# Log1p polynomial accumulated in SBUF instead of PSUM, with an earlier start of the next projection, in a four-layer image kernel

## The edit

The tile q of the polynomial is no longer a view of the projection's PSUM banks but of the SBUF tiles dB, which the following stage uses. With the banks free once ScalarE has read them, TensorE's next projection waits for ScalarE's Relu of the previous pass and no longer for VectorE's last operation of that pass.

```diff
-                self.l0_steps(passes, xw, dtw, (hs, hc), (dA, Bs))
+                self.l0_steps(passes, xw, dtw, (hs, hc), (dA, Bs), dB)
...
-    def l0_steps(self, passes, xw, dtw, ebufs, rbufs):
+    def l0_steps(self, passes, xw, dtw, ebufs, rbufs, qb):
...
                     for t in range(DT):
                         if i:
-                            pe.wait_ge(sp_out, DT * (i - 1) + t + 1)
+                            pe.wait_ge(sp_in, 3 * (DT * (i - 1) + t) + 2)
...
-                    q = [PS[:, 4 + 2 * t:6 + 2 * t, :].rearrange("p a f -> p (a f)")[:, 0:p.L] for t in range(DT)]
+                    q = [qb[t][:, 0:p.L] for t in range(DT)]
```

## What the kernel has to compute

```python
def _ssm(x, xw, dtw, dtb, Al, Dv, g, be):
    xd = jnp.einsum('bdl,kd->blk', x, xw)
    dts = xd[..., :R_DT]
    Bs = xd[..., R_DT:R_DT + n]
    Cs = xd[..., R_DT + n:]
    delta = jax.nn.softplus(jnp.einsum('blr,dr->bld', dts, dtw) + dtb)
    dA = jnp.exp(delta[..., None] * A)
    dBx = delta[..., None] * Bs[:, :, None, :] * xt[..., None]
    ...
```

## Where the time went without the edit

| what | value |
|---|---|
| time, median of 3 | 14918.89 us |
| profiled execution: time / span | 14913.02 / 14911.2 us |
| GpSimd busy | 10626.3 us (71%), 9221 instructions |
| VectorE busy | 10026.3 us (67%) |
| TensorE busy | 8054.6 us (54%) |
| ScalarE busy | 3294.6 us (22%) |
| gathers (line 124) | 9216, mean 1153 ns |
| software-generated DMA | 14.3% of 16 engines' span |

### Its profile

The page is one execution under the profiler, slowest core; times in us unless marked ns, Lnnn a source line. Parts: engine busy times, 40 slices in busy tenths (PEclk is TensorE's granted clock), DMA queues, the critical chain, the costliest instruction groups (busy, mean ns, idle before and its releaser), DMA issues. The chain is left out here.

```text
span 14911.2 us, 97001 instructions
## 1 busy us (share of the span) xinstructions
PE 8054.6 (54%) x31008; PEld 3930.4 (26%) x31008; DVE 10026.3 (67%) x9944; ACT 3294.6 (22%) x4747; POOL 10626.3 (71%) x9221
## 2 busy tenths in 40 slices
PE   5671457555576456564575456655575555750005
PEld 3240224223242223222242223323142222420002
DVE  6753886669775796659776696758866696753333
ACT  2330233113230233112231132202321132310000
POOL 0007887778777787778877787778877788777771
PEclk7895678777788678786787778886787777885558
DMA  1012112421132212321123211321124211231111
GB/s 67 9 34 67 41 39 61 104 74 36 54 79 77 69 35 61 99 79 38 51 64 93 71 36 58 89 88 42 39 61 104 74 36 53 72 84 59 54 54 45
DMA packets 890428, 913.02 MB, mean 61 GB/s; under 512 B 692417, under 2 KB 702657, under 8 KB 880642
## 3 DMA queue, kind: packets, MB, share of 16 engines
q0 software_dynamic: 294912, 604.57, 14.3%
q1 hardware_dynamic: 594946, 301.65, 7.1%
HBM read 770.26 MB, written 135.28 MB: 61 GB/s over the span
## 5 line engine op out<-in xcount | busy, mean ns | idle before, releaser
L124 POOL DMA_INDIRECT gat<-corner_tables,idx x9216 | 10625.9, 1153 | 3998.5 <-issue 2789.0
L138 DVE TENSOR_TENSOR gat<-gat,wts 128x1152 f32<-128x1152 f32 x1024 | 1388.8, 1356 | 2473.7 <-DMA gat<-corner_tables,idx 2342.3
L764 PE MATMUL PS<-hc,ident 128*128 128x512 f32 (+2 forms) x4096 | 1974.9, 643 | 1558.6 <-DVE hc L820 1510.4
L142 DVE TENSOR_REDUCE dcn<-gat 128x32 f32<-128x1152 f32 x1024 | 2158.1, 2107 | 38.8
L764 PEld LDWEIGHTS PS<-hc,ident 128*128 128x128 f32 x4096 | 938.3, 272 | 2410.3 <-DVE hc L820 1927.8
L855 DVE TENSOR_TENSOR_SCAN hs<-dA,dB 128x1024 f32<-128x1024 f32 (+2 forms) x672 | 1536.1, 2287 | 28.9 <-issue 19.3
L1062 PE MATMUL PS<-ident,E 128*128 128x128 f32 x4096 | 599.3, 294 | 450.9 <-ACT ET L1131 253.9
L820 DVE TENSOR_TENSOR hc<-hs,Cs 128x1024 f32<-128x1024 f32 x672 | 805.9, 1199 | 42.0 <-PE PS L764 42.0
L1141 ACT ACTIVATE E<-PS,nmax 128x1024 f32<-128x1024 f32 x512 | 569.9, 1113 | 1001.7 <-DVE nmax L1196 776.0
L780 ACT ACTIVATE Cs<-PS 128x1024 f32<-128x1024 f32 x296 | 302.7, 1023 | 2122.3 <-DVE hc L820 2122.3
L1196 DVE TENSOR_REDUCE nmax<-PS 128x1 f32<-128x1024 f32 x512 | 601.7, 1217 | 155.6 <-PE PS L1051 155.6
(11 more groups left out here) (252 smaller groups left out, 11040.5 us busy)
## 6 DMA issues: line engine op xcount, KB each, us to landing
gat<-corner_tables,idx POOLq DMA_INDIRECT x9216
corner_tables<-xp SPq DMA_DIRECT2D x1024, 64.0 KB, 2.2
D<-in_dist_dram SPq DMA_DIRECT2D x8, 4096.0 KB, 14.4
wqkv<-in_qkv_w_dram SPq DMA_DIRECT2D x8, 3072.0 KB, 12.0
corner_tables<-gat SPq DMA_DIRECT2D x1, 17280.0 KB, 55.1
X<-in_x_dram SPq DMA_DIRECT2D x32, 512.0 KB, 5.3
w_in<-in_in_w_dram SPq DMA_DIRECT2D x16, 1024.0 KB, 5.8
w_c<-in_c_w_dram SPq DMA_DIRECT2D x16, 1024.0 KB
```

What stands on the lines that cost most here:

```text
L124: nc.gpsimd.indirect_dma_start(bd.gat[n % NG][:, k * 4 * CG:(k + 1) * 4 * CG], None, bd.rows, bass.IndirectOffsetOnAxis(ap=bd.idx[:, m, g ...
L138: nc.vector.tensor_tensor(v, v, wv, ALU.mult).then_inc(self.prod, 1)
L142: nc.vector.tensor_reduce(bd.dcn[m % 2][:, g * CG:(g + 1) * CG], gat[:].rearrange("p (k c) -> p c k", c=CG), AX.X, ALU.add).then_inc(self. ...
L764: mm = nc.tensor.matmul(PS[:, p.ybank(t, d, h), 0:p.hl], self.ident[:], src[:, j, h * p.hl:(h + 1) * p.hl], start=(c == 0 and j == 0), sto ...
```

## On the chip

Run time went up by 0.7%.

The changed kernel took 15031.19 us (median of 4 executions, 15008.22 to 15036.38); the kernel before, 14920.1 us. The ratio is 1.007, 95% interval 1.0053 to 1.0088: slower by 79 to 131 us. The profiled execution took 14996.37 us (span 14994.6), the shortest of the changed kernel, so its rows show +83.4 us of span where the medians show +111 us.

The account below looks back on a forecast made before the run. GpSimd, with its indirect gathers, was taken to bound the kernel from the end of image 0's preparation. 14919 us plus 143 us for seven images' delayed gathers minus 16 us saved in image 0 gave 15046 us, range 14985 to 15085.

Parts of the forecast that it names:

- That GpSimd bounds the kernel: From the end of image 0's preparation, gathers wait only on 0.30 us issue gaps, plus 10.0 us per image for index table.
- The price per long pass: Steps stage, beside the polynomial: gathers take 2.02 us instead of 0.94, 6.8 fewer issued, worth 8.5 us per long pass.
- the two short passes: Steps stage, the 256-wide and 64-wide passes, whose operations are short: an estimated 1.5 us lost per image.
- The addition of q and r: Steps stage: this addition also gets two SBUF inputs, about 1 us more per long pass.
- the sum: Whole kernel: 20.5 us per image, 143 us over seven images, less 16 us: 14919 + 143 - 16 = 15046 us.
- slower gathers collide more elsewhere: Outside the polynomial: a possibility that the range allowed for, with no size of its own.
- Image 0's saving: Image 0's steps stage, without gathers beside it: 14.4 us of VectorE idle time and 2 us of shorter operations, 16 us.
- shorter operations: Image 0's steps stage: the first polynomial operation may get a little shorter in SBUF, 2 us more saved.
- That the overlap buys nothing beside gathers: Steps stages of the seven images beside gathers: VectorE time saved buys nothing, since VectorE waits for gathered units anyway.

## Looking back

### Why the prediction was right

The prediction was of the right sign and near in size: 15046 us forecast, 15031 us measured, inside its range. Its mechanism held; the sizes of some terms did not. It forecast +127 us, the medians show +111 us, and the two traced executions, in which alone the terms can be checked, only +83 us; that the medians' total lies as near as 16 us is in part luck, given the spread between executions (14996 to 15036 us with the change).

**The main cause.** The change makes the kernel 0.7% slower. GpSimd's indirect gathers set the pace of the kernel from the first image's index table on, and the change doubles the time of those gathers that run beside the polynomial. VectorE's scalar_tensor_tensor now has two inputs in SBUF (q and e) instead of one in PSUM and one in SBUF; beside it a gather takes 1.97 us instead of 0.94 us, though VectorE's own time stays the same (18.25 and 18.18 us for 16 operations). Two kernels separate this, both with q in SBUF and with TensorE's projection waiting as late as before: with e moved to PSUM the gathers in the polynomial were back at 0.94 us and the time at ratio 1.0 to the kernel before (0.999 to 1.0009); with e in SBUF it was 1.0063 (1.0048 to 1.0078). With the change made in image 0 alone, which has no gathers beside its steps stage, the ratio was 0.9992 (0.9983 to 1.0001).

**That GpSimd bounds the kernel** was read from its waits: besides its 0.30 us issue gaps it waited only 10 us per image for the index table. After the change the same waits remain, and the account closes: first gather 13.6 us earlier, gathers 97.6 us busier, together +84.0 us for +83.4 us of span. VectorE is 67% busy and GpSimd 71% on the page; the share did not name the bound, the list of waits did.

**The price per long pass** was taken from the depthwise convolution, another scalar_tensor_tensor with two SBUF inputs, beside which a gather took 2.02 us. Forecast: 7.8 gathers issued where 14.6 were, 8.5 us lost per pass. Measured: one gather per 2.27 us, so 8.0 in 18.2 us; the over-time of the gathers (what they take beyond an undisturbed one's 0.944 us) was 7.7 us in the polynomial of each long pass of image 1 (8.5 forecast) and 0.3 us in the two short passes together (1.5 forecast): an operation of 256 elements, one every 0.34 us, holds a gather up by only 0.1 us. The addition of q and r also delayed gathers, by 2.05 us per image as forecast. All in all the steps stage cost 17.0 us per image (22.9 against 5.9 us of over-time, the same within 0.4 us in all seven images), where 20.5 us was forecast. The difference is these shorter delays, and the operations that weigh gathered units, which happened to hit gathers less (2.4 us instead of 4.1 us of over-time in image 1). Against them stands a term that the sum left out: beside the first polynomial operations, now from SBUF to SBUF, one gather per long pass took 1.34 us instead of 0.94 us, 0.8 us in image 1. Seven images: 119 us, not 143.

**What the sum did not have** is the scan stage, which follows the steps stage. The range allowed that slower gathers collide more elsewhere; in the traces they collided less. There the over-time of the gathers fell from 1239.5 to 1211.9 us, by 27.6 us, and with q in SBUF but the late wait put back it was 1216.2 us; in the two kernels without the loss it was 1272.2 us (e in PSUM) and 1256.2 us (the change in image 0 alone). The scan stage's instructions are the same in all of them. One image's scan stage has between 168 and 194 us of over-time, depending on how gathers fall on VectorE's operations. That the two slow kernels are the two lowest may mean that their backlog of 9 gathers at the start of the stage changes this alignment for the better; with one trace of each kernel this is not shown, and the cause stays open. All other stages together changed by about 7 us.

**Image 0's saving** was put at 14.4 us of idle time and 2 us of shorter operations, 16 us; it was 13.6 us. VectorE's idle time before the first polynomial operations went from 17.7 to 7.0 us, 10.7 us and not 14.4, because ScalarE's three operations per half (Abs, Relu, Exp) still reach VectorE late in the second and third pass: 2.26 us of wait is left before the third pass's second half. The rest came in the main from the first polynomial operations (0.69 instead of 1.23 us each at 1024 elements), worth about as much as was thought. With q in SBUF and the late wait put back, image 0's steps stage took 84.4 us, against 87.9 us before and 74.4 us with the whole change, so 10.0 us of the saving are the earlier projection's.

**That the overlap buys nothing beside gathers** holds: image 1's steps stage took 125.0 us with the early projection and 125.1 us with the late one, q in SBUF in both. In the seven other images the units that VectorE weighs between passes already cover the next pass's projection. Of the 46.3 us of idle time before the first polynomial operation, 28.6 us lie in seven images, nearly all of it in the first pass, which waits for nothing of the change; after the change it is 28.9 us (35.9 less 7.0).

The Trainium skill, SBUF — State Buffer, section "Who interferes with whom", says that a VectorE instruction with two SBUF inputs contends with a GpSimd instruction that reads SBUF, and that one with at most one SBUF input, outside the two-port modes, does not. The traces agree for the polynomial: 1.97 us with two, 0.94 us with one, on gathers that read their row numbers from an SBUF tile. The operation with one SBUF input beside which a gather did take longer (1.34 us) is the one whose time fell from 1.23 to 0.69 us between SBUF tiles; no run shows which mode it was in.

### What to carry to other kernels

Before moving an operand of VectorE between PSUM and SBUF, look at what GpSimd does beside it: an operation whose own time does not change can double the time of an indirect DMA that GpSimd issues, as here, and if the waits of GpSimd show nothing but its issue gap, that is the kernel's time. Here it was enough to leave one of the two inputs, the one that ScalarE writes, in PSUM. Measure such a loss by the duration of GpSimd's own instructions, since the stage in which it arises may show only a third of it (here 5.6 of 17.0 us) and hand the rest on as backlog.

### What the runs showed of the hardware

- A gather beside back-to-back 1024-element operations with two SBUF inputs does not stop for their whole run: it gets through once in two operations (every 2.27 us, operations every 1.14 us). Beside the 256-element form (one every 0.34 us) it takes 1.04 us, hardly more than the 0.94 us that it takes undisturbed.
- tensor_tensor with two SBUF inputs acts like scalar_tensor_tensor: beside the pair of q + r a gather took 1.97 us, and before the change, when q was in PSUM, 0.94 us. What it costs depends on where the gather starts: with e in PSUM, where the pair has the same two SBUF inputs, one that started 1.0 us into the pair's 2.35 us took 1.01 us.
- The first polynomial operation, a tensor_scalar of 1024 elements, takes 0.69 us from SBUF to SBUF and 1.22 to 1.23 us when it reads from PSUM or writes to it, and beside the fast form a gather took 1.34 us; scalar_tensor_tensor gains nothing (18.25 and 18.18 us for 16).
- The same program spreads by up to 0.4% between executions (14879.82 to 14935.28 us with the change in image 0 alone), and in the traces the over-time of the gathers in a single scan stage varies between 168 and 194 us with the same instructions. Of the 47 us by which the traced execution with e in PSUM is longer than that of the kernel before, 33 us are such over-time.
